# Routed experts in blocks of 256 and 128 rows, with tokens stationary and weights streamed 512 columns at a time

**Profiler page.** How to read it: one execution, slowest core, us unless ns; L and a number is a source line. 1 busy time by engine, 2 the same in 40 slices (tenths; PEclk the granted TensorE clock), 3 DMA queues, 4 the chain that set the end, 5 groups by cost and what they waited for, 6 DMA issues and landing times.

```text
span 3660.2 us, 61004 instructions
## 1 busy us (share of the span) xinstructions
PE 3219.4 (88%) x19240; PEld 2849.1 (78%) x19240; DVE 2305.4 (63%) x4120; ACT 1712.8 (47%) x3254; POOL 1439.2 (39%) x1130
## 2 busy tenths in 40 slices
PE   5687357658999998999999898999999999999993
PEld 5566245547888886788888778999999999999993
DVE  4799989997888885355655524455554545454544
ACT  3343223334555554255555524555555555555552
POOL 3453223433344443234333323444444444444445
PEclk9898668879999999999999999999999999999997
DMA  6200020021111114300000155555555565655556
GB/s 218 88 13 29 27 81 11 11 77 42 46 50 44 50 44 161 126 28 30 21 32 25 40 194 200 194 204 196 205 192 203 192 206 194 208 192 203 192 201 221
DMA packets 122082, 429.23 MB, mean 117 GB/s; under 512 B 13088, under 2 KB 20256, under 8 KB 119840
## 3 DMA queue, kind: packets, MB, share of 16 engines
q1 hardware_dynamic: 102000, 374.43, 29.8%
q0 software_dynamic: 6848, 29.36, 2.1%
q10 hardware_dynamic: 13168, 24.65, 1.8%
HBM read 353.95 MB, written 74.45 MB: 117 GB/s over the span
## 4 chain that ended last, share of the span: by engine, by line
PE 65%; DVE 18%; issue 10%; ACT 2%; DMA 2%; POOL 1%; DVEq 1%; SPq 0%; POOLq 0%; ACTq 0%
PE banks L441 21%; PE banks L442 20%; PE banks L443 20%; DVE acc L1127 6%; DVE m L988 2%; PE banks L1672 2%; DVE acc L996 1%; DVE PT_lo L1226 1%; DVE turned L1115 1%; DVE probs L1209 1%; DVE scaled L1113 1%; PE banks L1740 1%; DVE turned L1114 1%; POOL ow_lo L1490 1%; DMA g_b<-ys_d,slots 0%
## 5 line engine op out<-in xcount | busy, mean ns | idle before, releaser
L1506 POOL TENSOR_TENSOR wdn_lo<-we,wdn_hi 128x512 fp32r<-128x512 f32 x322 | 571.8, 1776 | 837.4 <-ACT wdn_hi L860 837.4
L441 PE MATMUL banks<-xeT_hi,wgu_hi 128*128 (+1 forms) x2576 | 730.0, 283 | 1.5 <-DVE xeT_lo L1300 1.5
L443 PE MATMUL banks<-xeT_hi,wgu_lo 128*128 (+1 forms) x2576 | 729.6, 283 | 0.0
L442 PE MATMUL banks<-xeT_lo,wgu_hi 128*128 (+1 forms) x2576 | 729.5, 283 | 0.0
L1444 POOL TENSOR_SCALAR probs<-probs,rinv 128x128 f32<-128x128 f32 (+6 forms) x224 | 349.7, 1568 | 686.9 <-DVE rinv L1215 686.9
L1017 DVE TENSOR_TENSOR wgu_lo<-we,wgu_hi 128x1024 fp32r<-128x1024 f32 x324 | 397.1, 1226 | 175.8 <-ACT wgu_hi L850 167.8
L441 PEld LDWEIGHTS banks<-xeT_hi,wgu_hi 128*128 128x128 f32 x2576 | 494.0, 192 | 14.9 <-issue 1.9
L442 PEld LDWEIGHTS banks<-xeT_lo,wgu_hi 128*128 128x128 f32 x2576 | 494.0, 192 | 11.6
L443 PEld LDWEIGHTS banks<-xeT_hi,wgu_lo 128*128 128x128 f32 x2576 | 493.9, 192 | 0.0
L1308 DVE TENSOR_TENSOR hf<-banks,sg 128x256 f32<-128x256 f32 x322 | 136.8, 425 | 373.6 <-ACT sg L842 373.6
L850 ACT ACTIVATE wgu_hi<-we 128x1024 fp32r<-128x1024 f32 x322 | 335.5, 1042 | 0.0
(11 more groups left out here) (250 smaller groups left out, 7868.8 us busy)
## 6 DMA issues: line engine op xcount, KB each, us to landing
we<-in_we SPq DMA_DIRECT2D x324, 768.0 KB, 4.2
oT_d<-oT SPq DMA_DIRECT2D x64, 256.0 KB, 2.1
oT_raw<-oT_d SPq DMA_DIRECT2D x32, 512.0 KB, 3.5
xs_d<-zero SPq DMA_DIRECT2D x23, 512.0 KB, 5.4
xe<-xs_d SPq DMA_DIRECT2D x23, 512.0 KB, 5.6
ys_d<-ye ACTq DMA_DIRECT2D x23, 512.0 KB, 4.7
wh_raw<-in_wh SPq DMA_DIRECT2D x32, 320.0 KB, 2.9
ow_raw<-in_ow SPq DMA_DIRECT2D x32, 256.0 KB, 3.6
```

The source lines that it names most:

```text
L441: pe.matmul(out, left[0], right[0], start=start, stop=False, skip_group_check=True)
L442: pe.matmul(out, left[0], right[1], start=False, stop=False, skip_group_check=True)
L443: return pe.matmul(out, left[1], right[0], start=False, stop=stop, skip_group_check=True)
L1506: pool.tensor_tensor(wdn[1][:, 1 - q, :], we[:, (m + 1) % NWR, 2 * D:], plain(wdn[0][:, 1 - q, :]), ALU.subtract).then_inc(wdnlo_ok.sem, w ...
```

**Starting point.**

| | before |
|---|---|
| time, median of 3 runs | 3660.45 us (3657.07 to 3662.88) |
| span of the profiled execution | 3660.2 us |
| TensorE matmul busy | 3219.4 us (88%) |
| VectorE busy | 2305.4 us (63%) |
| ScalarE busy | 1712.8 us (47%) |
| GpSimd busy | 1439.2 us (39%) |
| read from memory | 353.95 MB |
| chain that ended last | PE 65%, DVE 18%, issue 10% |

**Computes.**

```python
xn = _layernorm(x, axis=-1)
x = x + attention(xn, ...) + ffn(xn, gate_w, w1, w2, w3)

# ffn
router_probs = jax.nn.softmax(x_flat @ gate_w, axis=-1)
topk_w, topk_idx = jax.lax.top_k(router_probs, 2)
topk_w = topk_w / jnp.sum(topk_w, axis=-1, keepdims=True)
sort_idx = jnp.argsort(topk_idx.reshape(-1))
x_rep_sort = jnp.take(x_flat, sort_idx // 2, axis=0)
h = jax.lax.ragged_dot(x_rep_sort, w1, group_sizes)
h = jax.nn.silu(h) * jax.lax.ragged_dot(x_rep_sort, w3, group_sizes)
out_sort = jax.lax.ragged_dot(h, w2, group_sizes)
out = jnp.einsum('tkd,tk->td', out_rep, topk_w)
```

**Patch.** The expert stage is cut anew. The 23 blocks of 256 rows become 12 blocks of 256 rows and 15 of 128, in the order big, small, big, small, ..., and three small ones at the end: 39 tiles of 128 rows in place of 46. A chunk now has 256 hidden columns (seven per block, 1536 KB each) and goes through a ring of four buffers. A unit is one tile of rows with one chunk. In it the tokens are stationary and 512 columns of weights, 256 of `w1` beside 256 of `w3`, are streamed; the hidden product comes out with tokens on the partitions, and two transposes on TensorE turn it for the down products. Its rounded part and its rest are then taken from PSUM. The `w2` parts have four buffers, lie where the output projection had its tiles before, and are split after that projection's end. The copies of the results go from ScalarE to VectorE, and their stores from ScalarE's queue to SP's. The routing has about 30 more small operations on VectorE, to give each expert as many whole blocks of 256 as fit and then at most one block of 128, and to let leftover blocks of one kind take rows of the other. TensorE's order in step n is: up products of unit n + 2, transposes of unit n + 1, down products of unit n.

```diff
-KM = MF // P
+MC = 256
+KC = MF // MC
-NBLK = (2 * T - NE) // BLK + NE
-ROWS = NBLK * BLK
+UNITS = (2 * T - NE) // P + NE
+NBIG = 12
+NSMALL = UNITS - 2 * NBIG
+NBLK = NBIG + NSMALL
+ROWS = UNITS * P
-NWR = 7
+NRING = 4
+NDOWN = 4
+UP_HALF = KD * MC
+BODY = 4
...
+def block_table():
+    kinds = ["big", "small"] * NBIG + ["small"] * (NSMALL - NBIG)
...
+        width = 2 if kind == "big" else 1
+        for c in range(KC):
+            for t in range(width):
+                units.append((n, c, t))
...
+def split_at(n):
+    if n + 1 < len(MOE_UNITS) and closes_chunk(n + 1) and unit_chunk(n + 1) + 2 < NBLK * KC:
+        return unit_chunk(n + 1) + 2
+    return None
+
+def down_split_at(n):
+    if n == 0:
+        return NDOWN - 1
+    if closes_chunk(n - 1) and unit_chunk(n - 1) + NDOWN < NBLK * KC:
+        return unit_chunk(n - 1) + NDOWN
+    return None
...
-        we = place("we", [P, NWR, 3 * D])
-        wgu = pair("wgu", [P, 2, 2 * D])
-        wdn = pair("wdn", [P, 2, D])
+        we = place("we", [P, NRING, 2 * KD * MC + 2 * D])
+        wgu = pair("wgu", [P, 2, 2, KD * MC])
...
+        wdn = pair("wdn", [P, NDOWN, 2 * D])
...
+            def chunk_load(k, block, c, expert):
+                chunk = block * KC + c
+                r, n = chunk % NRING, chunk + k * BODY_CHUNKS
+                sp.wait_ge(wdnlo_ok.sem, wdnlo_ok.at(n, NRING))
+                sp.wait_ge(wgulo_ok.sem, wgulo_ok.at(n * 2 + 1, 2 * NRING))
+                sp.dma_start(we[:, r, :], io["we"][expert * KC + c]).then_inc(we_in[r].sem, we_in[r].step)
...
+            def gate(k, n):
+                at = n + k * BODY_UNITS
+                act.wait_ge(gu_half.sem, gu_half.at(at * 2 + 1))
+                act.wait_ge(h_ok.sem, h_ok.at(at, 2))
+                act.activation(sg[:, n % 2, :], banks[:, n % 3, 0:MC], ACT.Silu).then_inc(silu_ok.sem, silu_ok.step)
+
+            def inner_hi(k, n):
+                at = n + k * BODY_UNITS
+                act.wait_ge(hT_full.sem, hT_full.at(at))
+                act.wait_ge(down.sem, down.at(at, 2))
+                act.activation(hT[0][:, n % 2, :], banks[:, 3 + n % 2, 0:MC], ACT.Copy).then_inc(hhi_ok.sem, hhi_ok.step)
+
+            def up_hi(k, chunk, n):
+                r = chunk % NRING
+                act.wait_ge(we_in[r].sem, we_in[r].at(chunk // NRING + k * (BODY_CHUNKS // NRING)))
+                for half in range(2):
+                    act.wait_ge(gu_half.sem, gu_half.at((n + k * BODY_UNITS) * 2 + half))
+                    act.activation(wgu[0][:, chunk % 2, half, :], we[:, r, half * UP_HALF:half * UP_HALF + UP_HALF], ACT.Copy).then_inc(wguhi_ok.sem, wguhi_ok.step)
+
+            def down_hi(k, chunk, n):
+                r = chunk % NRING
+                act.wait_ge(we_in[r].sem, we_in[r].at(chunk // NRING + k * (BODY_CHUNKS // NRING)))
+                if n is not None:
+                    act.wait_ge(down.sem, down.at(n + k * BODY_UNITS))
+                act.activation(wdn[0][:, chunk % NDOWN, :], we[:, r, 2 * UP_HALF:], ACT.Copy).then_inc(wdnhi_ok.sem, wdnhi_ok.step)
...
+            def inner(k, n):
+                at = n + k * BODY_UNITS
+                dve.wait_ge(silu_ok.sem, silu_ok.at(at))
+                dve.wait_ge(hT_full.sem, hT_full.at(at, 2))
+                dve.tensor_tensor(hf[:, n % 2, :], banks[:, n % 3, MC:2 * MC], sg[:, n % 2, :], ALU.mult).then_inc(h_ok.sem, h_ok.step)
...
+            def up(k, n):
+                block, c, t = MOE_UNITS[n]
+                at, chunk = n + k * BODY_UNITS, unit_chunk(n)
+                pe.wait_ge(h_ok.sem, h_ok.at(at, 3))
+                if c == 0:
+                    pe.wait_ge(xelo_ok.sem, xelo_ok.at(unit_tile(n) + k * BODY_TILES))
+                for half in range(2):
+                    pe.wait_ge(wgulo_ok.sem, wgulo_ok.at((chunk + k * BODY_CHUNKS) * 2 + half))
+                    for i in range(2):
+                        kd = half * 2 + i
+                        last = three(pe, banks[:, n % 3, :], cut(xeT[block % 2], slice(None), t, kd),
+                                     cut(wgu, slice(None), chunk % 2, half, slice(i * 2 * MC, i * 2 * MC + 2 * MC)), kd == 0, kd == KD - 1)
+                    last.then_inc(gu_half.sem, gu_half.step)
+
+            def turn_inner(k, n):
+                at = n + k * BODY_UNITS
+                pe.wait_ge(h_ok.sem, h_ok.at(at))
+                pe.wait_ge(hlo_ok.sem, hlo_ok.at(at, 2))
+                for m in range(2):
+                    last = pe.transpose(banks[:, 3 + n % 2, m * P:m * P + P], hf[:, n % 2, m * P:m * P + P], ident[:])
+                last.then_inc(hT_full.sem, hT_full.step)
+
+            def down_rows(k, n):
...
+                pe.wait_ge(hlo_ok.sem, hlo_ok.at(at))
+                pe.wait_ge(wdnlo_ok.sem, wdnlo_ok.at(chunk + k * BODY_CHUNKS))
...
+                for m in range(2):
+                    last = three(pe, banks[:, down_bank(block, t), :], cut(hT, slice(None), n % 2, slice(m * P, m * P + P)),
+                                 cut(wdn, slice(None), chunk % NDOWN, slice(m * D, m * D + D)), c == 0 and m == 0, c == KC - 1 and m == 1)
                 last.then_inc(down.sem, down.step)
...
+            def moe_step(k, n):
+                if n + 2 < len(MOE_UNITS):
+                    up(k, n + 2)
+                if n + 1 < len(MOE_UNITS):
+                    turn_inner(k, n + 1)
+                if rows_turned_at(n):
+                    turn_rows(k, *rows_turned_at(n))
+                down_rows(k, n)
```

More of the change, by code:

```diff
@@ L95, in split_group, with unit_chunk, unit_tile, closes_chunk @@
     return b * PAIRS * each + NPR + hp * each + u * (NT0 + NPR + NT1)
+def block_table():
+    kinds = ["big", "small"] * NBIG + ["small"] * (NSMALL - NBIG)
+    units, blocks, tiles, of_kind = [], [], 0, {"big": 0, "small": 0}
+    for n, kind in enumerate(kinds):
+        width = 2 if kind == "big" else 1
+        first = len(units)
+        for c in range(KC):
+            for t in range(width):
+                units.append((n, c, t))
+        row = of_kind[kind] * BLK if kind == "big" else NBIG * BLK + of_kind[kind] * P
+        blocks.append((kind, width, first, tiles, row, of_kind[kind]))
+        of_kind[kind] += 1
+        tiles += width
+    return units, blocks
+MOE_UNITS, MOE_BLOCKS = block_table()
+BODY_UNITS = MOE_BLOCKS[BODY][2]
+BODY_TILES = MOE_BLOCKS[BODY][3]
+BODY_CHUNKS = BODY * KC
+BODIES = 2 * NBIG // BODY
+def unit_chunk(n):
+    block, c, t = MOE_UNITS[n]
+    return block * KC + c
+def unit_tile(n):
+    block, c, t = MOE_UNITS[n]
+    return MOE_BLOCKS[block][3] + t
+def closes_chunk(n):
+    block, c, t = MOE_UNITS[n]
+    return t == MOE_BLOCKS[block][1] - 1
+def last_unit(block, t):
+    _, width, first, _, _, _ = MOE_BLOCKS[block]
+    return first + (KC - 1) * width + t
+def rows_turned_at(n):
+    block = MOE_UNITS[n][0]
+    _, width, first, _, _, _ = MOE_BLOCKS[block]
+    if block + 1 == NBLK:
+        return None
+    for t in range(MOE_BLOCKS[block + 1][1]):
+        if n == first + (6 if width == 2 else 1 + 2 * t):
+            return block + 1, t
+    return None
+def split_at(n):
+    if n + 1 < len(MOE_UNITS) and closes_chunk(n + 1) and unit_chunk(n + 1) + 2 < NBLK * KC:
+        return unit_chunk(n + 1) + 2
+    return None
+def down_split_at(n):
[3 more added lines that the diff above has]
+        return unit_chunk(n - 1) + NDOWN
+    return None
+def down_ago(block, t):
+    if block < 2 * NBIG:
+        return (3 if t == 0 else 2) if block % 2 == 0 else 1
+    return 3 if block == 2 * NBIG else 2
+def down_bank(block, t):
+    if block < 2 * NBIG:
+        return 5 + (t if block % 2 == 0 else 1)
+    return 5 + block % 2
 class Ev:
@@ L417, in build @@
         rt_pe = ev("rt_pe", "pe")
-        xeT_full = ev("xeT_full", "pe", 2)
-        gu_full = ev("gu_full", "pe")
-        down = ev("down", "pe", 2)
+        xeT_full = ev("xeT_full", "pe")
+        gu_half = ev("gu_half", "pe", 4)
+        hT_full = ev("hT_full", "pe", 2)
+        down = ev("down", "pe", NDOWN + 1)
         spare = {}
@@ L474, in first_weights, with expert_of @@
                 sp.dma_start(wh_raw[:], io["wh"][0]).then_inc(wh_in.sem, wh_in.step)
[L476 to L485, removed]
+            def expert_of(k, block):
+                big = block < 2 * NBIG and block % 2 == 0
+                slot = block // 2 if big else NBIG + (block // 2 if block < 2 * NBIG else block - NBIG)
+                slot = slot + k * (BODY // 2)
+                where = owner[0:1, slot:slot + 1] if isinstance(slot, int) else owner[0:1, bass.ds(slot, 1)]
+                return sp.value_load(where, min_val=0, max_val=NE - 1)
@@ new lines, in chunk_load, with rows_load @@
+            def chunk_load(k, block, c, expert):
[4 more added lines that the diff above has]
+                sp.dma_start(we[:, r, :], io["we"][expert * KC + c]).then_inc(we_in[r].sem, we_in[r].step)
+            def rows_load(k, block):
```

(167 more changed lines are left out.)

187 lines of the change are left out of this document (82 added, 105 removed).

**Effect.** Change in run time: -2.6%.

| | before | after |
|---|---|---|
| time, median | 3658.76 us (3656.69 to 3662.88, 4 runs) | 3560.58 us (3559.45 to 3566.04, 4 runs) |
| ratio, 95% interval | | 0.9736 (0.9723 to 0.975) |
| span of the profiled execution | 3660.2 us | 3558.7 us |
| expert stage, first turn of rows to last matmul | 1397.1 us | 1291.4 us |

The kernel became 98 us faster, 2.6%. By the two spans it is 101.5 us: the expert stage is 105.6 us shorter, it begins 6.4 us later (2212.8 us against 2206.5), and what follows it is about 2 us shorter.

What follows compares the result with a forecast made beforehand. TensorE was taken to set the expert stage's pace: about 1388 us falls to 1203, 185 less. Giving back 30 us in small blocks and 10 us for routing and start leaves about 145: 3515 us, 8 in 10 between 3460 and 3590.

Steps and rivals of the forecast that it cites:

- the number of tiles: Expert stage: less padding, 39 tiles x 7 chunks = 273 units replace 322 chunks, 1140 us at 4.18 us a unit.
- TensorE's own work: Expert stage: 1140 us of matmuls plus 63 us for 702 transposes at 0.09, 1203 us, 185 less than before.
- the loss: Given back from TensorE's 185 us: 30 us in small blocks, 10 us for routing and later start of down weights.
- 30 us for the small blocks: The 15 blocks of 128 rows: 0.3 us a unit given back over 105 units, 30 us.
- 10 us for routing and start: Longer routing on VectorE and later start of the down weights: 10 us given back.
- The limit that the forecast feared: Small blocks: four-slot ring fails to hide doubled loads, 2 us a chunk, 210 us, ending near 3690 us; slower: 0.05.
- ScalarE's work in a small block: Blocks of 128 rows: ScalarE has 3.93 us of work, plus the row tiles, beside a unit of 4.38 us.

**Why the prediction was right, and where its sum was off.**

The forecast was 3515 us with a range of 3460 to 3590, and the change measured 3560.58 us, 98 us faster where about 145 was forecast.

**The main cause of the gain is the number of tiles.** The expert stage now walks 39 tiles of 128 rows where it walked 46, that is 273 units of 4.33 us in place of 322 chunks of 4.26, because blocks of 128 rows waste fewer padded slots. (A unit is one tile with 256 hidden columns, a chunk of before two tiles with 128: the same work.) This was forecast, and a run shows it: with the new working order but 46 tiles the kernel took 3796 us, 235 us more than the changed kernel and 139 us more than the kernel before the change. The streaming of 512 columns with the tokens stationary gains nothing by itself. A unit is 0.07 us longer than the chunk of before, since the two transposes of the silu product cost 0.14 us and the 18 matmuls, with 4.19 us, nearly what the 30 did.

**TensorE's own work was sized right.** The forecast was 1203 us for the stage, from 18 matmuls at 0.232 us a unit and transposes at 0.09. With both losses described below taken away the stage took 1205 us. Against the 1397 us of before that is 192 us of gain in reach.

**The step that failed is the loss, in kind and in size.** The forecast set 30 us for the small blocks, where it looked at loads and ScalarE, and 10 us for routing and start, 40 in all. The stage lost 86 us (1291.4 less 1205.4) to two things that it did not name, and loads and ScalarE cost nothing that the runs show. That 3560.58 us still lies in the range is owed to the right sum for TensorE and to a range that left 75 us upwards; the causes that used up most of these were not foreseen.

- *54 to 70 us: VectorE and GpSimd in each other's way.* Both split weights by subtracting one SBUF operand from another, and one waits while the other is at it. In a small block, one unit of 4.33 us has to hold two subtractions of VectorE, 2 x 1.22, and one of GpSimd, 2.34 at the least: 4.78 us if they go one after the other. (The last small blocks took 35.6 us for seven units, 5.1 each.) VectorE's subtraction went from 1.226 us to a mean of 1.693 us in 600 us amid the stage, with a longest of 3.44 (about its own 1.22 and nearly all of GpSimd's 2.34), and TensorE waited for it. With GpSimd as busy as before, but filling with zeros and reading nothing, the subtraction was never longer than 1.226 us and the kernel took 3489 us, 71 less (70 of the stage). With the jumps gone already, the same edit was worth 54 us of the stage. The kernel before seems to have had this conflict too, but GpSimd came second and had slack, so its rows showed it only as GpSimd's 1809 ns where its shortest was 1293. The Trainium skill says this in SBUF — State Buffer, Who interferes with whom: a VectorE instruction with two SBUF inputs contends with a GpSimd instruction that reads SBUF, not with one that only writes it, and the loser blocks for the whole instruction. The traces agree, with 1.226 us against 3.44 us.
- *16 to 32 us: the jump back to the head of the loop.* The body of TensorE's loop grew from 926 instructions in the trace to 1949, and its branch from 0.21 us to between 6.4 and 7.8 us when taken, four times. Each time 4.9 to 6.4 us passed from the start of one matmul to the start of the next, and then TensorE ran for 3 to 5 us mostly at the 1.2 GHz level (granted clock 0.50 to 0.59 in the 4 us behind the gap). The same instructions written out without a loop took 3528 us, 32 less; with the conflict gone as well it was 16. The Trainium skill, in Runtime: NRT & Kernel Launch, Instruction fetch mechanics, says that a taken branch to code outside the window that is held has to fetch it before it goes on. The traces agree: the loop of before ran from 2280 to 3540 us without one instruction packet, the longer loop moved two to four while each taken branch lasted, and the next matmul started 0.29 us after the branch's end. So 926 instructions needed no fetching, and with 1949 there was some; the view does not say for which engine, and no run shows where between the two the limit lies.
- *6 us outside the stage: the routing.* It was forecast as part of the 10 us, rightly. The operations of the routing on VectorE went from 92 to 119 in the trace. From the last product of the index to the next matmul, the first projection of attention, there were 19.6 us before and 26.0 after, and the stage began 6.4 us later.

**The limit that the forecast feared was not there.** It took 343 GB/s as full, from 199 GB/s at a share of 0.58, and feared that small blocks, which want 359 GB/s, would wait for weights. With the conflict and the jumps away, the transfers in small blocks moved 369 GB/s at a share of 0.95 with no wait of TensorE; the same division gives 388 GB/s there. It is close to full, but it did not bind. The forecast also summed ScalarE's work in a small block, 3.93 us, and did not sum that of VectorE and GpSimd together, which was the sum that exceeded the unit.

The stage's account: 192 us gained by fewer tiles, less 54 for the conflict, less 32 for the jumps, is 106. (The two losses overlap: taken away in the other order, the conflict is worth 70 and the jumps 16.) With the later start of 6 us and an end about 2 us shorter it is the 101.5 us between the two spans.

**What to carry to other kernels.**

When a block gets smaller and its weights stay the same, sum for the smallest block the work of every helper engine against TensorE's time, and sum VectorE and GpSimd together for operations that read two SBUF operands. Here the conflict went away when GpSimd only wrote; reading from elsewhere was not tried. If both must read SBUF, arrange that the engine with slack is the one that waits, as it seems to have been in the kernel before. When a loop body is unrolled further, look up in the trace the duration of its branch and whether instruction packets move while it runs: a jump that cost 0.21 us at half the size cost 6.4 to 7.8 us here.

**What the runs showed of the hardware.**

- A GpSimd fill that is as long as its subtraction (2.55 us against 2.62) left VectorE at 1.22 us, where the subtraction had it at up to 3.44; it is what GpSimd does, not how long it is busy, that VectorE waits for.
- A taken branch of TensorE lasted 0.21 us with 926 instructions from branch to branch and 6.4 to 7.8 us with 1949, VectorE's was followed by 4.0 to 4.8 us of nothing in the longer loop, and ScalarE's in the same loop by 0.2 us only.
- In 1260 us of the shorter loop no instruction packet moved; in 1220 us of the longer one 88 did.
- With weight loads of 1536 KB the transfers kept up 369 GB/s over two blocks while every engine worked.
